# A transformer block on one core: the pipeline's first steps written out by hand, and the order of TensorE's work in a step

## What was changed

The steps -3 to -1 go, and their work is written out ahead of step 0 on each engine: VectorE rotates batch 0 (both token tiles in one) and makes its third parts, ScalarE's queue issues batch 0's k stacks, and batch 0's max scores go by turns to max_ps and exp_ps. The maxima's three rows are placed by one DMA. TensorE transposes the identity in some places (busy, idle). In a step, t1 and max scores 6 go ahead of t6, and the last exponential's scores ahead of qkv1. VectorE chooses the experts of batches 0 to 14 ahead of step 16 and those of batch 15 within it; GpSimd's order in inverse_std2 changes.

```diff
+Q_SLOTS, K_SLOTS = ((0, 3, 5), (1, 4), (2,)), ((0, 1, 2), (3, 4), (5,))
...
-FILLS = ("t4a", "t4b", "qa", "ka", "t5", "wo0", "wo1", "t6", "t1", "up", "qkv0", "down", "mt", "qkv1")
+FILLS = ("t4a", "t4b", "qa", "ka", "t5", "wo0", "wo1", "t1", "t6", "up", "qkv0", "down", "mt", "qkv1")
...
-STEPS = range(-3, CH + 1)
+STEPS = range(CH + 1)
...
+AHEAD = (("t1", 0), ("t1", 1), ("t1", 2), ("qkv0", 0), ("qkv1", 0), ("qkv0", 1), ("qa", 0), ("ka", 0), ("qkv1", 1),
+         ("qkv0", 2), ("qkv1", 2), ("qa", 1), ("ka", 1), ("mt", 0))
...
+    order = list(AHEAD) + [(name, s + SHIFT[name]) for s in STEPS for name in FILLS if is_batch(s + SHIFT[name])]
...
+            def place_part(b, k, with_keys=True):
...
+                ready = (part0, part1, part2)[k]
...
+                sp.wait_ge(ready, 2 * b + 1)
+                for at in Q_SLOTS[k]:
+                    sp.dma_start(queries[HD * at:HD * (at + 1)].rearrange("p n t -> p (n t)"), src[:, k, Q_PART]) \
...
+                if with_keys:
+                    sp.wait_ge(ready, 2 * b + 2)
+                    for at in K_SLOTS[k]:
+                        sp.dma_start(keys[HD * at:HD * (at + 1)].rearrange("p n t -> p (n t)"), src[0:NS, k, K_PART]) \
+                            .then_inc(stacked[b % 2], 16)
...
-                for k in range(3):
-                    sp.dma_start(q_stack[b % STACKS][STACK + k:STACK + k + 1], max_t[b % 2][NH * k:NH * (k + 1), :]) \
-                        .then_inc(max_row[b % 2], 16)
+                sp.dma_start(q_stack[b % STACKS][STACK:KROWS].rearrange("p n t -> p (n t)"), max_t[b % 2][:]) \
+                    .then_inc(max_row[b % 2], 16)
...
-                place_rows(s + 2)
+                for k in range(3):
+                    place_part(s + 2, k)
...
 
+            for k in range(3):
+                place_part(0, k, with_keys=False)
+            place_part(1, 0)
+            place_max(0)
+            place_part(1, 1)
+            place_part(1, 2)
             for s in STEPS:
                 step(s)
...
+            def busy(dst, n):
+
+                for _ in range(n):
+                    pe.transpose(dst[:, 0:P], ident[:], ident[:])
+
+            pe.wait_ge(gen_ev, 4 * (GROUPS - 1))
+            busy(max_ps[:, 0], 24)
             pe.wait_ge(ident_cast, 1)
             pe.wait_ge(ld_w, 16 * 4)
...
+                dst = exp_ps if b == 0 and u % 2 else max_ps
                 for n, j, i in heads_of(u):
                     for t in range(TT):
-                        last = pe.matmul(max_ps[:, i, SEQ * t:SEQ * (t + 1)],
+                        last = pe.matmul(dst[:, i, SEQ * t:SEQ * (t + 1)],
...
-                    pe.wait_ge(max_row[b % 2], 48 * (b // 2 + 1))
+                    pe.wait_ge(max_row[b % 2], 16 * (b // 2 + 1))
...
+            def idle(s, n):
+
+                if s == CH:
+                    busy(max_ps[:, 0], n)
+
             def step(s):
                 pre, late, near, post = s + 3, s + 2, s + 1, s - 1
                 max_scores(near, 1)
+                if s == CH:
+                    pe.wait_ge(max_red, UNITS * CH)
                 values(post, 3)
-                exp_scores(s, 0)
+                if s > 0:
+                    exp_scores(s, 0)
                 max_scores(near, 2)
+                idle(s, 6)
                 fill("t4a", post)
                 fill("t4b", post)
                 exp_scores(s, 1)
                 max_scores(near, 3)
                 fill("qa", late)
                 fill("ka", late)
+                idle(s, 8)
                 fill("t5", post)
                 exp_scores(s, 2)
                 max_scores(near, 4)
                 values(s, 0)
+                idle(s, 5)
                 fill("wo0", post)
                 max_scores(near, 5)
                 exp_scores(s, 3)
                 fill("wo1", post)
+                fill("t1", pre)
+                max_scores(near, 6)
+                idle(s, 4)
                 fill("t6", post)
-                max_scores(near, 6)
-                fill("t1", pre)
                 exp_scores(s, 4)
                 values(s, 1)
+                idle(s, 5)
                 fill("up", post)
                 max_scores(near, 7)
                 exp_scores(s, 5)
                 fill("qkv0", pre)
+                idle(s, 7)
                 fill("down", post)
                 exp_scores(s, 6)
                 values(s, 2)
                 fill("mt", near)
                 max_scores(late, 0)
+                exp_scores(s, 7)
                 fill("qkv1", pre)
-                exp_scores(s, 7)
-
+
+            for name, b in AHEAD[:AHEAD.index(("qa", 1))]:
+                fill(name, b)
+            busy(max_ps[:, 0], 24)
+            max_scores(0, 0)
+            max_scores(0, 1)
+            fill("qa", 1)
+            fill("ka", 1)
+            pe.wait_ge(taken["qkv1"], 3)
+            for u in range(2, UNITS):
+                max_scores(0, u)
+                busy(bank("mt", 0), 4)
+            busy(bank("mt", 0), 8)
+            fill("mt", 0)
+            busy(max_ps[:, 0], 24)
+            exp_scores(0, 0)
+            max_scores(1, 0)
             for s in STEPS:
                 step(s)
...
+                take("t1", pre)
                 take("t6", post)
-                take("t1", pre)
                 exponentials(s, 4)
...
+            def place_keys(k):
+
+                act.wait_ge((part0, part1, part2)[k], 2)
+                for at in K_SLOTS[k]:
+                    act.dma_start(k_stack[0][HD * at:HD * (at + 1)].rearrange("p n t -> p (n t)"),
+                                  parts[0][0:NS, k, K_PART]).then_inc(stacked[0], 16)
+
+            for b in range(3):
+                take("t1", b)
+            first_part(0)
+            second_part(0)
+            for k in range(3):
+                place_keys(k)
+            first_part(1)
+            take("mt", 0)
+            second_part(1)
             for s in STEPS:
                 step(s)
 
-            act.wait_ge(gaps, 1)
...
 
+            for b in range(2):
+                inverse_std1(b)
+            for b in range(2):
+                add_bias(b)
+            rope(1, 0)
+            inverse_std1(2)
+            rope(1, 1)
+            add_bias(2)
+            for t in range(TT):
+                rope(2, t)
+            split_max(0)
+            third_part(1)
...
                 dve.wait_ge(max_mm, UNITS * b + u + 1)
+                src = exp_ps if b == 0 and u % 2 else max_ps
                 dve.tensor_reduce(neg_max[b % 2][:, :, :, g, c].rearrange("p t i -> p i t"),
-                                  max_ps[:].rearrange("p i (t k) -> p i t k", t=TT),
+                                  src[:].rearrange("p i (t k) -> p i t k", t=TT),
...
                 statistics(pre, 0, ("t1",), st1, ag1)
                 square(post)
+                if s == CH:
+                    choose(CH - 1, CH)
                 row_max(near, 7)
                 take("qkv0", pre)
                 take("down", post)
                 row_max(late, 0)
                 take("qkv1", pre)
 
+            def choose(b0, b1):
+
+                t0, t1 = b0 * TT, b1 * TT
+                dve.wait_ge(scaled, b1)
+                lg = h_all[:, b0:b1, :, D:DL].rearrange("p c t e -> p (c t) e")
+                spread_top = top1[:, t0:t1].rearrange("p (t o) -> p t o", o=1).to_broadcast([P, t1 - t0, NE])
+                link(dve.tensor_reduce(top1[:, t0:t1], lg, AX.X, ALU.max))
+                link(dve.tensor_tensor(is_top[:, t0:t1], lg, spread_top, ALU.is_equal))
+                link(dve.scalar_tensor_tensor(out=others[:, t0:t1], in0=is_top[:, t0:t1], scalar=-3.0e38, in1=lg,
+                                              op0=ALU.mult, op1=ALU.add))
+                link(dve.tensor_reduce(top2[:, t0:t1], others[:, t0:t1], AX.X, ALU.max))
+                dve.tensor_tensor(top2[:, t0:t1], top2[:, t0:t1], top1[:, t0:t1], ALU.subtract).then_inc(gaps, 1)
+                link(dve.tensor_reduce(n_top[:, t0:t1], is_top[:, t0:t1], AX.X, ALU.add))
+                link(dve.tensor_scalar(n_top[:, t0:t1], n_top[:, t0:t1], 1.0, None, ALU.is_equal))
...
+            def rope_first():
...
+
...
+                dve.wait_ge(taken["qkv1"], 1)
+                put(dve.tensor_tensor(rc, heads, table(cos_sb, 0, HD), ALU.mult))
+                put(dve.tensor_tensor(rs_[:, :, :, 0:half], pairs[:, :, :, :, 1], table(sin_sb, 0, half), ALU.mult))
+                link(dve.tensor_tensor(rs_[:, :, :, half:HD], pairs[:, :, :, :, 0], table(sin_sb, half, HD), ALU.mult))
+                for t in range(TT):
+                    q_to = rope_sum[:, t, 0:NH * HD].rearrange("p (c d n) -> p c n d", c=2, d=HD)
+                    split = lambda m: m[:, t, 0:NH].rearrange("p (c n) d -> p c n d", c=2)
+                    dve.tensor_tensor(q_to, split(rc), split(rs_), ALU.add)
+                k_to = rope_sum[:, :, NH * HD:QK_COLS].rearrange("p t (d j) -> p t j d", d=HD)
```

(95 more changed lines are left out.)

## The program it belongs to

```python
h = tok(log_dt, inv_A_real, A_imag, B_ri, x, 256)        # 2 * Re(sum_n C B dA^l)
h = h + attn(layernorm(h), Wq, bq, Wk, bk, Wv, bv, Wo, bo)
h = h + ffn(layernorm(h), Ws1, Ws2, W1, W2, Wr)
# attn
q, k = q * cos + rotate_half(q) * sin, k * cos + rotate_half(k) * sin
probs = softmax(einsum('bthd,bshd->btsh', q, k) / 4, axis=2)
out = einsum('btsh,bshd->bthd', probs, v).reshape(b, t, 256) @ Wo.T + bo
# ffn: shared part, and experts weighted by the truncated softmax of the top two logits
shared = square(relu(x @ Ws1)) @ Ws2
prob = trunc(einsum('tk,tke->te', softmax(top_vals), onehot))
```

## Baseline

| | |
|---|---|
| median of 3 runs | 532.84 us (531.03 to 535.1) |
| profiled execution's own time | 531.22 us |
| its span | 529.4 us |
| TensorE matmul busy | 436.9 us (83%) |
| VectorE busy | 380.9 us (72%) |
| ScalarE busy | 287.6 us (54%) |
| GpSimd busy | 238.6 us (45%) |
| TensorE's mean granted clock | 0.953 of full speed |

### One profiled run, no edit

The page is one execution under the profiler, slowest core; times in us unless marked ns, Lnnn a source line. Parts: engine busy times, 40 slices in busy tenths (PEclk is TensorE's granted clock), DMA queues, the critical chain, the costliest instruction groups (busy, mean ns, idle before and its releaser), DMA issues.

```text
span 529.4 us, 9904 instructions
## 1 busy us (share of the span) xinstructions
PE 436.9 (83%) x3458; PEld 302.8 (57%) x3458; DVE 380.9 (72%) x681; ACT 287.6 (54%) x443; POOL 238.6 (45%) x420
## 2 busy tenths in 40 slices
PE   1468998835578999999999999998999999889763
PEld 0368888823335656566665666566566656655432
DVE  6999999612666777787787868777787877766214
ACT  1398888711116556565554656645565564665540
POOL 6015555355363563644546364564736456322011
PEclk9869999986678999999999999999999999999999
DMA  7970000003213123141322214142240423310011
GB/s 221 216 140 1 0 0 0 0 0 76 37 39 76 36 85 68 50 95 33 88 60 78 67 52 95 43 95 55 65 95 23 96 49 89 62 58 22 23 40 41
DMA packets 34218, 32.69 MB, mean 62 GB/s; under 512 B 5440, under 2 KB 31488, under 8 KB 33920
## 3 DMA queue, kind: packets, MB, share of 16 engines
q1 hardware_dynamic: 34176, 32.14, 25.4%
HBM read 5.87 MB, written 8.39 MB: 27 GB/s over the span
## 4 chain that ended last, share of the span: by engine, by line
PE 61%; DVE 18%; ACT 7%; issue 5%; POOL 3%; SPq 2%; DMA 2%; DVEq 1%; POOLq 0%; ACTq 0%
PE rest_ps L473 11%; PE max_ps L442 10%; PE exp_ps L456 10%; PE rest_ps L494 6%; PE rest_ps L526 6%; DVE region L1055 5%; PE rest_ps L425 4%; DVE region L1047 4%; ACT arena L713 3%; PE rest_ps L535 3%; PE rest_ps L540 3%; PE rest_ps L517 2%; DVE neg_max L1094 2%; PE rest_ps L500 2%; PE rest_ps L489 1%
## 5 line engine op out<-in xcount | busy, mean ns | idle before, releaser
L1094 DVE TENSOR_REDUCE neg_max<-max_ps 128x4 f32<-128x1024 f32 x128 | 156.3, 1221 | 55.9 <-PE max_ps L442 54.7
L713 ACT ACTIVATE arena<-exp_ps 128x1024 f32<-128x1024 f32 x128 | 131.3, 1026 | 101.0 <-PE exp_ps L456 100.8
L442 PE MATMUL max_ps<-k_stack,region 96*128 96x256 bf16 x512 | 80.9, 282 | 14.3 <-DVE neg_max L1094 8.0
L456 PE MATMUL exp_ps<-region,k_stack 99*128 99x256 bf16 x512 | 77.8, 274 | 3.4 <-DMA region<-max_t 1.9
L473 PE MATMUL rest_ps<-arena,tokens 128*17 128x256 f32 x1024 | 67.7, 382 | 11.0 <-ACT arena L713 11.0
L442 PEld LDWEIGHTS max_ps<-k_stack,region 96*128 96x128 bf16 x512 | 46.5, 100 | 39.2 <-DVE neg_max L1094 20.0
L456 PEld LDWEIGHTS exp_ps<-region,k_stack 99*128 99x128 bf16 x512 | 47.3, 98 | 24.7 <-issue 6.8
L802 POOL TENSOR_TENSOR region<-region 128x448 f32<-128x448 f32 x32 | 35.8, 1142 | 53.6 <-DVE region L1047 53.6
L868 POOL TENSOR_TENSOR arena<-arena 128x512 bf16<-128x512 f32 x16 | 18.5, 1154 | 82.1 <-ACT arena L741 82.1
L494 PE MATMUL rest_ps<-wqkv_sb,h_feat 128*128 128x392 f32 x128 | 52.4, 537 | 0.1
L473 PEld LDWEIGHTS rest_ps<-arena,tokens 128*17 128x17 f32 x1024 | 23.4, 96 | 38.2 <-ACT arena L713 15.2
(11 more groups left out here) (164 smaller groups left out, 720.8 us busy)
## 6 DMA issues: line engine op xcount, KB each, us to landing
region<-arena SPq DMA_DIRECT2D x96, 128.0 KB, 3.4
x_keep<-arena SPq DMA_DIRECT2D x16, 256.0 KB, 2.3
out<-h_all SPq DMA_DIRECT2D x16, 256.0 KB, 2.1
k_stack<-arena SPq DMA_DIRECT2D x96, 32.0 KB, 3.0
h_all<-in_xh SPq DMA_DIRECT2D x1, 2048.0 KB, 13.8
h_all<-in_xh SPq DMA_DIRECT2D x2, 1024.0 KB, 20.7
arena<-region SPq DMA_DIRECT2D x2, 512.0 KB, 9.7
region<-max_t SPq DMA_DIRECT2D x48, 8.0 KB, 1.9
```

The costliest lines, as they stand in the source:

```text
L442: last = pe.matmul(max_ps[:, i, SEQ * t:SEQ * (t + 1)], q_stack[b % STACKS][0:STACK, n, P * t:P * (t + 1)], k_stack[b % STACKS][0:STACK, j ...
L456: last = pe.matmul(exp_ps[:, i, SEQ * t:SEQ * (t + 1)], k_stack[b % STACKS][0:KROWS, j, P * t:P * (t + 1)], q_stack[b % STACKS][0:KROWS, n ...
L713: act.activation(probs[g % 2][:, 2 * half:2 * half + 2, :], exp_ps[:], ACT.Exp, scale=SCALE) \
L1094: dve.tensor_reduce(neg_max[b % 2][:, :, :, g, c].rearrange("p t i -> p i t"), max_ps[:].rearrange("p i (t k) -> p i t k", t=TT), AX.X, AL ...
```

## Timing with the edit

New time over old: 0.9512, so faster.

The changed kernel takes 506.85 us, median of 4 runs (506.31 to 508.11), beside 533.07 us of the kernel before in 4 runs: a ratio of 0.9512, 95% interval 0.947 to 0.9553.

What follows compares the result with a forecast made beforehand. The prediction took TensorE to set the pace once the pipeline runs. From 532.8 us it subtracted 16 for the steps, 8 for the start and 3.5 for the end, giving 505.3; it predicted 505 us, range 496 to 514.

Steps and rivals of the forecast that it cites:

- The steps: Steady pipeline steps: two TensorE waits filled by moved work, 1.1 us on each of 15 steps, 16 us in all.
- The start: Pipeline start: first exponential's scores about 13 us sooner, less 5 us for batch 1's late stack, counted as 8 us.
- the maxima, in two buffers: Pipeline start: batch 0's eight maxima go at VectorE's 1.24 us each, about 10 us.
- The loss after it: Pipeline start: batch 1's stack lands late and the next max scores wait for it; 5 us taken back.
- Batch 0's stack: Pipeline start: lands some 3 us sooner than 130.4, with SyncE and ScalarE sharing twelve issues and rotation on VectorE.
- The end: Kernel's end: expert choice leaves the chain, 2.5 us, and the single max-row DMA saves about 1 us; 3.5 us.
- The DMA of the maxima: Near the end: a single max-row DMA saves about 1 us.
- The idle transposes: Drain of the pipeline: TensorE's idle transposes fit in its waits.

## Review

### Why the time fell by 26 us, and which terms were off

The main cause of the fall from 533.07 to 506.85 us is the order of TensorE's work inside a step, not the rewritten start of the pipeline. In ten steps of the kernel before, from 220 to 450 us, TensorE stood still at two places in each: about 0.67 us for the last exponential ahead of the values matmuls, and 0.62 us for VectorE's projection add ahead of the transpose that needs it (t6). The change puts other work of the same step between producer and consumer. The kernel before with nothing but these two moves took 514.16 us beside 533.54 us, so they alone give 19.4 us, with an interval of 15.8 to 24.1. Put back one at a time in the changed kernel, the move of the last exponential's scores ahead of a qkv matmul costs 8.25 us, that of the first transposes of a batch (t1) ahead of t6 11.1 us, and each restores just its own wait, 0.6 to 0.7 us a step. All the rest of the change, the written-out start among it, is left with the 7.3 us between 514.16 and 506.85.

The forecast was 505 us. Its mechanism in the steps was right, but its sizes were off in both directions, and that the total came so near is in part luck.

- **The steps, forecast 16 us, measured 18.1** from the first to the last down matmul, the last matmul that a batch needs (330.1 to 312.0 us). The forecast was that both waits are filled by work that each step holds anyway, 1.1 us on each of 15 steps, as VectorE was thought to give a tenth back. The filling was as forecast and the size was not. In the eleven steps up to batch 11's down the gain was 16.3 us, about 1.5 a step and more than the two idle times together. A wait also costs the up to 0.17 us by which neighbouring groups of matmuls else overlap in the record, and from start to start the two places became 0.78 and 0.74 us shorter. VectorE's chain still had room: from 200 to 460 us TensorE waits for VectorE 0.9 us once and 0.7 us once. In the last four steps the gain was only 1.8 us in all. There no batch is left whose t1 and qkv matmuls could fill the waits, and the wait for the projection add is back, 0.62 us ahead of 478.38. So 1.1 us was too little in eleven steps and too much in four, and the sum came near by luck.
- **The start, forecast 8 us, measured 5.2** up to batch 0's down, and 2.6 of those were there with the two moves alone. This is the term that was mis-sized most. The first half of it was right: the first exponential's scores were to come 13 us sooner (the forecast's own numbers add up to 13.9) and came 12.0 sooner, and the maxima, in two buffers, took 9.8 us (129.33 to 139.13), as forecast. The loss after it, taken as 5 us, was larger: only 5.0 of the 12.0 us are left at the next exponential's scores. Batch 1's stack came late by 2.97 us, which was foreseen. Two turns of max scores over the single buffer, 147.91 to 152.19, were not: the kernel before had done them while it waited for batch 0's maxima. With batch 1's stack placed early the wait went, and the kernel took 503.72 us, 3.1 us less by the medians.
- **Batch 0's stack, forecast 3 us sooner, measured 1.1** (129.3 for 130.4). Rotation on VectorE let the first q transposes start 1.0 us sooner (117.84 for 118.84), but this was lost again: ScalarE makes the second parts before it issues, and the chain reaches the issues at 120.93 where it had reached them at 120.82. Sharing the twelve issues moved the start of the last transfer from 127.65 to 123.97, 3.7 us, but that transfer then took 5.31 us to land where it had taken 2.77, probably since the q transfers of the other queue were under way beside it. The Trainium skill, page "Trainium Kernel Development and Optimization", section Key Constraints, says that DMAs from several queues run on the same DMA engines and that issuing from several saves only issue time. The trace agrees: of 3.7 us of issue time saved, 2.5 went into the landing.
- **The end, forecast 3.5 us, measured 1.8** behind the last down matmul. The choice of experts left the chain as forecast, 2.5 us (523.93 to 526.44 before, nothing after). But from the chain's last instruction to the end of the span it went from 1.8 to 2.6 us. What ends there is now probably the last output store, issued at 500.70 us with 2.1 us to land as the median; no run tests that. The DMA of the maxima, said to save 1 us near the end, saved 0.3, and ahead of that matmul: 3.04 us of issues and landing (490.66 to 493.70) became 2.70. The idle transposes, said to fit in waits of the drain, did not shorten the last step: between the last two down matmuls it took 16.1 us (482.52 to 498.59) where it had taken 15.9 (505.97 to 521.91).

The sum of the three terms was 27.5 us and the span gave 25.1; the steps' 2 us too little and 4.5 us too much elsewhere partly cancel.

### What to carry to other kernels

When the busiest engine runs its list in order and its list of waits shows the same short wait once in every step, look for independent work of the same step that can be moved between the producer and its consumer: here two moves of a line or two made about 19 of 26 us. Size the gain from start to start in the timeline, since the idle time of the list is less than what the wait costs, and count only the steps that still hold the work to be moved. Check each move by putting it back alone, for the two may cover the same wait. For a pipeline's start, follow the gain past the first milestone: 12 us at the first exponential's scores were 5 at the next, since what had been hidden behind the old delay now stands on the path.

### What the runs showed of the hardware

- The granted clock can fall in a drain whose matmuls are short and wait on each other, but does not always. With the two moves alone it was 0.83 and 0.82 of full speed in the windows from 495 to 505 us and 0.52 from 505 to 510, close to the lower of its two levels, 1.2 of 2.4 GHz. The kernel before, with the same waits, was granted 1.00 in every window from 475 to 525 us. The runs of both spread over 6 us, and the longest have a lower mean clock than the shortest: 517.67 us at 0.935 and 511.56 at 0.952 with the moves alone, 536.70 at 0.941 and 530.45 at 0.953 before. The Trainium skill, page "TensorE: Matmul & The Clock Gate", Part 1, says that the throttled clock is the default and activity releases it. The drain with the moves alone agrees with that; the drain of the kernel before, at 1.00, shows no fall.
- The changed kernel transposes the identity in the waits of the last step, was granted 1.00 there up to 500 us, and its four runs lie within 1.8 us. That the transposes did this is not shown, since no run leaves them out alone.
- A burst of transposes did not keep the clock up where TensorE takes turns with VectorE over one buffer. 24 transposes ran from 140.67 us for 2.84 us, and yet from 145 to 160 us 0.66 was granted. A group of four max-score matmuls there shows 1.03 us instead of 0.61, and a turn takes 2.35 us (149.84 to 152.19) instead of 1.93 (147.91 to 149.84).
